# K and V of all batches projected in the filling part and fetched back from DRAM in the steps

**Profiler page.** How to read it: one execution, slowest core, us unless ns; L and a number is a source line. 1 busy time by engine, 2 the same in 40 slices (tenths; PEclk the granted TensorE clock), 3 DMA queues, 4 the chain that set the end, 5 groups by cost and what they waited for, 6 DMA issues and landing times.

```text
span 719.7 us, 10875 instructions
## 1 busy us (share of the span) xinstructions
PE 693.0 (96%) x3708; PEld 562.1 (78%) x3708; DVE 481.6 (67%) x815; ACT 380.9 (53%) x783; POOL 222.5 (31%) x186
## 2 busy tenths in 40 slices
PE   4779999999999999999999999999999999999996
PEld 3467887878788787888878788787878878787786
DVE  5674776857577684757768476775747768574834
ACT  5656463656546365563636556364664635565331
POOL 2833313333231333323233331333323133330300
PEclk9699999999999999999999999999999999999999
DMA  8120040402104040220404003040310404020011
GB/s 326 39 73 1 14 145 15 146 1 87 71 14 144 1 155 2 68 89 14 144 0 139 19 29 129 14 144 0 104 53 14 144 14 145 1 87 1 17 57 58
DMA packets 20835, 48.83 MB, mean 68 GB/s; under 512 B 2768, under 2 KB 8016, under 8 KB 18640
## 3 DMA queue, kind: packets, MB, share of 16 engines
q1 hardware_dynamic: 20384, 47.81, 19.9%
q10 hardware_dynamic: 432, 0.77, 0.3%
HBM read 31.79 MB, written 16.78 MB: 67 GB/s over the span
## 4 chain that ended last, share of the span: by engine, by line
PE 93%; DVE 4%; ACT 1%; DMA 1%; issue 0%; SPq 0%; DVEq 0%
PE late L693 17%; PE late L695 17%; PE late L694 17%; PE late L856 8%; PE early L776 4%; PE early L757 4%; PE early L693 3%; PE early L695 3%; PE early L694 3%; PE evens L786 2%; PE odds L693 2%; PE odds L695 2%; PE odds L786 2%; PE odds L694 2%; PE evens L716 2%; PE early L724 2%
## 5 line engine op out<-in xcount | busy, mean ns | idle before, releaser
L313 POOL TENSOR_TENSOR xT_lo<-xT,xT_hi 128x512 fp32r<-128x512 f32 x60 | 75.5, 1289 | 224.5 <-DVE xT_hi L530 224.5
L338 POOL TENSOR_TENSOR x1T_lo<-x1T,x1T_hi 128x512 fp32r<-128x512 f32 x64 | 82.8, 1326 | 163.4 <-ACT x1T_hi L449 163.4
L693 PE MATMUL late<-x1T_hi,w1T_hi 128*128 128x512 f32 x256 | 102.5, 400 | 0.0
L694 PE MATMUL late<-x1T_lo,w1T_hi 128*128 128x512 f32 x256 | 101.1, 395 | 0.0
L695 PE MATMUL late<-x1T_hi,w1T_lo 128*128 128x512 f32 x256 | 100.8, 394 | 0.0
L693 PE MATMUL late<-hT_hi,w2T_hi 128*128 128x512 f32 (+1 forms) x248 | 98.8, 398 | 0.0
L695 PE MATMUL late<-hT_hi,w2T_lo 128*128 128x512 f32 (+1 forms) x248 | 97.4, 393 | 0.0
L694 PE MATMUL late<-hT_lo,w2T_hi 128*128 128x512 f32 (+1 forms) x248 | 96.9, 391 | 0.0
L541 DVE TENSOR_TENSOR hT_lo<-hT,hT_hi 128x512 fp32r<-128x512 f32 x64 | 43.9, 686 | 74.9 <-ACT hT_hi L405 74.9
L404 ACT ACTIVATE hT<-late,b 128x512 f32<-128x512 f32 x64 | 44.0, 687 | 93.4 <-PE late L695 92.9
L547 DVE SCALAR_TENSOR_TENSOR x2T<-late,b,x1T 128x512 f32<-128x512 f32 (+1 forms) x62 | 44.6, 719 | 57.5 <-PE late L695 57.5
(11 more groups left out here) (139 smaller groups left out, 1345.0 us busy)
## 6 DMA issues: line engine op xcount, KB each, us to landing
outT_dram<-outT SPq DMA_DIRECT2D x64, 256.0 KB, 2.2
xT<-xT_dram SPq DMA_DIRECT2D x15, 1024.0 KB, 6.7
late_keysT<-ctxT_dram SPq DMA_DIRECT2D x16, 240.0 KB, 2.6
keys<-ctx_dram SPq DMA_DIRECT2D x16, 240.0 KB, 3.5
early_keysT<-ctxT_dram SPq DMA_DIRECT2D x15, 240.0 KB, 3.4
xT<-xT_dram SPq DMA_DIRECT2D x4, 256.0 KB, 7.3
x2T<-w1T_dram SPq DMA_DIRECT2D x1, 1024.0 KB, 8.4
outT<-w2T_dram SPq DMA_DIRECT2D x1, 1024.0 KB, 10.3
```

The source lines that it names most:

```text
L313: nc.gpsimd.tensor_tensor(xT_lo[:, c, :], xT[p][:, c, :], xT_hi[:, c, :].bitcast(fp32), SUB).then_inc(x_split, 1)
L338: nc.gpsimd.tensor_tensor(x1T_lo[:, c, :], x1T[:, c, :], x1T_hi[:, c, :].bitcast(fp32), SUB).then_inc(x1_split, 1)
L693: nc.tensor.matmul(out, w_hi, m_hi, start=first and n == 0, stop=False)
L694: nc.tensor.matmul(out, w_hi, m_lo, start=False, stop=False)
```

**Old kernel.**

| what | value |
|---|---|
| median of 3 runs | 723.04 us |
| the profiled execution's own time | 721.52 us |
| span in its profile | 719.7 us |
| PE busy | 693.0 us (96%) |
| DVE busy | 481.6 us (67%) |
| ACT busy | 380.9 us (53%) |
| POOL busy | 222.5 us (31%) |
| chain that ended last | PE 93%, DVE 4%, ACT 1%, DMA 1% |
| mean DMA rate over the span | 68 GB/s |

**Reference program.**

```python
Qh = (Q @ W_q).reshape(b, lq, H, DK)
Kh = (K @ W_k).reshape(b, lk, H, DK)      # K and V are both the context, 120 rows a batch
Vh = (V @ W_v).reshape(b, lk, H, DV)
scores = jnp.einsum('bqhd,bkhd->bhqk', Qh, Kh) * scale
attn = jax.nn.softmax(scores, axis=-1)
ctx = jnp.einsum('bhqk,bkhd->bqhd', attn, Vh).reshape(b, lq, H * DV)
X = Q + ctx @ W_o
h = jax.nn.relu(X @ w1.T + b1)
x2 = h @ w2.T + b2 + X
# second layer, on x2 and the context rows themselves
weights = jax.nn.softmax(jnp.einsum('brd,bfd->brf', x2, context), axis=-1)
out = x2 + jnp.einsum('brf,bfd->brd', weights, context)
```

**Modification.** The first batch's K and V are projected as before. K and V of batches 1 to 15 are projected in the fill, in groups of four, four, four and three batches. The context of a group is loaded into buffers that are not yet in use; K of a group goes through one copy and V through four strided copies into other such buffers, and from there into two DRAM tensors. Each step then fetches K (32 x 480) and V (120 x 256) of one batch; K is rounded and split by one instruction each instead of four, and V comes with its columns of ones, without a copy. The products of K and V leave the steps, and the Q products that stood around them are divided anew: one chunk before the late transposes and two behind them. In the fill the loads of the second weight matrix and its rounding move back.

```diff
+GROUPS = [range(1, 5), range(5, 9), range(9, 13), range(13, 16)]
...
+        k_raw = early_keysT
...
+        k_kept = nc.dram_tensor("k_kept", (BATCHES, PROJ, KEYS), fp32, kind="Internal").ap()
+        v_kept = nc.dram_tensor("v_kept", (BATCHES, KEYS, HEADS * PAIR_ROWS), fp32, kind="Internal").ap()
+        keys_home = [[x1T[:, i, 0:CHUNKS * KEYS] for i in range(4)],
+                     [t[:, 0:CHUNKS * KEYS] for t in (even_numer, even_sum, swapped_sum, inv_sum)],
+                     [x1T[:, 2, 0:CHUNKS * KEYS], x1T[:, 3, 0:CHUNKS * KEYS],
+                      late_probs[:, :, :].rearrange("p t k -> p (t k)"), late_norm[:, :, :].rearrange("p t k -> p (t k)")],
+                     [hT[:, 0, 0:CHUNKS * KEYS], hT[:, 1, 0:CHUNKS * KEYS], late_keysT[:, :, :].rearrange("p c k -> p (c k)")]]
+        k_home = [attnT[:, 0:CHUNKS * KEYS], x1T[:, 0, 0:CHUNKS * KEYS], x1T[:, 1, 0:CHUNKS * KEYS],
+                  late_probs[:, :, :].rearrange("p t k -> p (t k)")]
+        v_home = [[keys[0][:, :], keys[1][:, :]], [x2T[0:KEYS, 0, :], x2T[0:KEYS, 1, :]],
+                  [x2T[0:KEYS, 2, :], x2T[0:KEYS, 3, :]], [outT[0:KEYS, 0, :], outT[0:KEYS, 1, :]]]
...
-            def load_early_keysT(b):
-                sp.dma_start(early_keysT[:, :, :], ctxT_d[bass.ds(b, 1)].rearrange("o p c k -> p (o c) k")).then_inc(early_keysT_loaded, 16)
+            def load_group(g, members):
+                for i in members:
+                    sp.dma_start(keys_home[g][i], ctxT_d[GROUPS[g][i]].rearrange("p c k -> p (c k)")).then_inc(group_loaded[g], 16)
+            def keep_k(g):
+                sp.wait_ge(group_k_copied, g + 1)
+                size = len(GROUPS[g])
+                sp.dma_start(k_kept[GROUPS[g].start:GROUPS[g].stop].rearrange("b r k -> r b k"),
+                             k_home[g][:, 0:size * KEYS].rearrange("r (b k) -> r b k", k=KEYS)).then_inc(group_k_kept[g], 16)
+            def keep_v(g):
+                for j in range(2):
+                    sp.wait_ge(group_v_copied, 2 * g + j + 1)
+                    members = GROUPS[g][2 * j:2 * j + 2]
+                    sp.dma_start(v_kept[members.start:members.stop].rearrange("b k c -> k b c"),
+                                 v_home[g][j][:, 0:len(members) * HEADS * PAIR_ROWS].rearrange("k (b c) -> k b c", c=HEADS * PAIR_ROWS)
+                                 ).then_inc(group_v_kept[g], 16)
+            def load_k(n):
+                sp.wait_ge(k_built, 2 * n)
+                sp.dma_start(k_raw[0:PAIR_ROWS, :, :], k_kept[bass.ds(n, 1)].rearrange("o (pair r) k -> r (o pair) k", r=PAIR_ROWS)).then_inc(k_loaded, 16)
+            def load_v(n):
+                sp.wait_ge(pv_mm, 2 * n)
+                sp.dma_start(v_ones[:, :, :], v_kept[bass.ds(n, 1)].rearrange("o k (h c) -> k (o h) c", h=HEADS)).then_inc(v_loaded, 16)
...
+            load_group(0, range(4))
             sp.dma_start(w1T[:, :, :], w1T_d).then_inc(w1_loaded, 16)
-            sp.dma_start(w2T[:, :, :], w2T_d).then_inc(w2_loaded, 16)
+            load_group(1, range(4))
             load_x(1, 1)
-            sp.wait_ge(v_mm, 1)
-            load_early_keysT(1)
-            load_late_keysT(0)
+            sp.dma_start(w2T[:, :, :], w2T_d).then_inc(w2_loaded, 16)
+            load_group(2, range(2, 4))
+            load_group(3, range(3))
+            keep_k(0)
+            sp.wait_ge(group_v_mm, 1)
+            load_group(2, range(2))
+            keep_v(0)
+            sp.wait_ge(group_k_kept[0], 16)
+            load_k(1)
+            keep_k(1)
+            keep_v(1)
+            sp.wait_ge(group_v_kept[0], 32)
+            load_v(1)
+            keep_k(2)
+            keep_v(2)
+            sp.wait_ge(group_v_kept[0], 32)
             load_keys(0, 0)
             load_keys(1, 1)
+            keep_k(3)
+            keep_v(3)
+            load_late_keysT(0)
+            for g in range(1, len(GROUPS)):
+                sp.wait_ge(group_k_kept[g], 16)
+                sp.wait_ge(group_v_kept[g], 32)
...
-                    sp.wait_ge(v_mm, b + 2)
-                    load_early_keysT(b + 2)
                     sp.wait_ge(x1_done, CHUNKS * b + CHUNKS)
                     load_x(b + 2, p)
+                    load_k(b + 2)
+                    load_v(b + 2)
...
+                    for g in (1, 2):
+                        for j in range(2):
+                            nc.gpsimd.memset(v_home[g][j], 1.0).then_inc(group_ones_set, 1)
...
                     pool.wait_ge(w2_split, CHUNKS)
+                    for j in range(2):
+                        nc.gpsimd.memset(v_home[3][j], 1.0).then_inc(group_ones_set, 1)
...
                     pool.wait_ge(keys_split, b + 1)
+                if not has_late:
+                    build_k(a + 1)
                 if has_early:
                     for c in range(CHUNKS):
                         pool.wait_ge(x1_rounded, CHUNKS * a + c + 1)
                         nc.gpsimd.tensor_tensor(x1T_lo[:, c, :], x1T[:, c, :], x1T_hi[:, c, :].bitcast(fp32), SUB).then_inc(x1_split, 1)
                     pool.wait_ge(x1_split, CHUNKS * (a + 1))
-                if has_early and has_next:
+                if has_early and has_next and has_late:
                     build_k(a + 1)
...
-            def copy_v(n, first_batch=False):
-                act.wait_ge(v_mm, n + 1)
-                if not first_batch:
-                    act.wait_ge(pv_mm, 2 * n)
-                bank = late[0] if first_batch else early[0]
-                halves = bank[0:KEYS, 0:PROJ].rearrange("k (pair odd d) -> k pair odd d", odd=2, d=HEAD_DIM)
+            def round_k(n):
+                act.wait_ge(k_loaded, 16 * n)
+                nc.scalar.copy(k_parts[0:PAIR_ROWS, :, :], k_raw[0:PAIR_ROWS, :, :]).then_inc(k_rounded, 1)
+            def copy_first_v():
+                act.wait_ge(v_mm, 1)
+                halves = late[1][0:KEYS, 0:PROJ].rearrange("k (pair odd d) -> k pair odd d", odd=2, d=HEAD_DIM)
                 pairs = v_ones[:, :, :].rearrange("k (pair odd) c -> k pair odd c", odd=2)
                 nc.scalar.copy(pairs[:, :, 0, 0:HEAD_DIM], halves[:, :, 0, :])
                 nc.scalar.copy(pairs[:, :, 1, HEAD_DIM:2 * HEAD_DIM], halves[:, :, 1, :]).then_inc(v_copied, 1)
+            def copy_group_k(g):
+                act.wait_ge(group_k_mm, g + 1)
+                if g == 1:
+                    act.wait_ge(group_v_mm, 1)
+                if g == 3:
+                    act.wait_ge(group_v_mm, 3)
+                width = len(GROUPS[g]) * KEYS
+                nc.scalar.copy(k_home[g][:, 0:width], late[0][:, 0:width]).then_inc(group_k_copied, 1)
+            def copy_group_v(g):
+                act.wait_ge(group_v_mm, g + 1)
+                act.wait_ge(group_ones_set, 2 * g + 2)
+                for j in range(2):
+                    size = len(GROUPS[g][2 * j:2 * j + 2])
+                    halves = late[1][0:KEYS, 2 * j * PROJ:(2 * j + size) * PROJ].rearrange("k (pair odd d) -> k pair odd d", odd=2, d=HEAD_DIM)
+                    pairs = v_home[g][j][:, 0:size * HEADS * PAIR_ROWS].rearrange("k (pair odd c) -> k pair odd c", odd=2, c=PAIR_ROWS)
+                    nc.scalar.copy(pairs[:, :, 0, 0:HEAD_DIM], halves[:, :, 0, :])
+                    nc.scalar.copy(pairs[:, :, 1, HEAD_DIM:2 * HEAD_DIM], halves[:, :, 1, :]).then_inc(group_v_copied, 1)
+            def round_w2(c):
+                if c == 0:
+                    act.wait_ge(w2_loaded, 16)
+                nc.scalar.copy(w2T_hi[:, c, :], w2T[:, c, :]).then_inc(w2_rounded, 1)
...
+            round_first_k()
             stack_q(0)
-            copy_v(0, first_batch=True)
+            copy_first_v()
+            copy_group_k(0)
...
-            act.wait_ge(w2_loaded, 16)
-            for c in range(CHUNKS):
-                nc.scalar.copy(w2T_hi[:, c, :], w2T[:, c, :]).then_inc(w2_rounded, 1)
+            copy_group_v(0)
...
-                    for i in range(HEADS):
+                    for i in range(4):
+                        exp(i)
+                    if not has_late:
+                        copy_group_k(1)
+                    for i in range(4, HEADS):
                         exp(i)
                     part_evens()
+                if not has_late:
+                    copy_group_v(1)
+                    for c in range(CHUNKS):
+                        round_w2(c)
+                    copy_group_k(2)
...
+                if not has_late:
+                    round_k(a + 1)
+                    stack_q(a + 1)
+                    copy_group_v(2)
+                    copy_group_k(3)
...
-                if has_next:
+                if not has_late:
+                    copy_group_v(3)
+                if has_next and has_late:
                     round_k(a + 1)
-                    copy_v(a + 1)
                     stack_q(a + 1)
...
                 dve.wait_ge(k_rounded, n + 1)
```

(141 more changed lines are left out.)

**Effect.** New time over old: 1.0133, so slower.

The changed kernel takes 732.62 us (median of four runs, 732.3 to 734.66), the kernel before 723.63 us beside it. The ratio is 1.0133, with a 95% interval of 1.0113 to 1.0152: it is slower, by 1.3%.

A forecast was written before the change was run, and what follows sets the result against it. TensorE was taken to set the loop's pace. From 723.0 us: 23.5 less in the steps, 10 more in the fill, 3 more for late probabilities, 1.3 less for a Q stack wait, giving 711 us, range 705.5 to 717.5.

The forecast's parts named there:

- What limits the loop and what leaves it: In the loop: TensorE sets the pace; fourteen steps each lose 1.68 us of K and V matmuls, -23.5 us.
- The fill: Before the loop: takes on the same K and V work, 13.5 us of it covered by idle time, growing about 10 us.
- a wait that vanishes: First full step: TensorE no longer waits 1.3 us for its Q stack, -1.3 us.
- The forecast's strongest rival: Fill and steps: fill covers nothing (+23.5 us), wait in steps grows (+7 us), 729 us; slower by over 0.5% given 0.03.
- its serial fill: In the rival's fill: a serial chain of copies, stores and bank hand-overs that covers nothing, +23.5 us.
- the wait of 0.5 us for the late probabilities: In the rival's steps: the wait before the output products grows to 0.5 us, +7 us.
- The late probabilities: In the steps: without K and V as cover, a wait of about 0.2 us opens before the output products, +3 us.

**Why the prediction was wrong.**

**The main cause.** The change made VectorE's split of K read and write SBUF only, and left it late in each step, in the middle of GpSimd's work on the low part of x1. The subtraction then takes 1.16 us where it takes 0.65 alone, and the copy 1.40 us where it takes 0.40. VectorE adds the batch's output only behind them, and TensorE, which needs the bank that this empties, waits 1.14 us in each of fourteen steps, 16.0 us in all. With the same work but the two instructions run 7.6 us earlier in the step, at a place where GpSimd is idle, the kernel took 707.28 us instead of 732.62. With the larger part of GpSimd's work on x1 left out and VectorE's program unchanged it took 711.5 us. So it is the overlap, not the amount of work.

**What limits the loop and what leaves it: right.** The forecast said that TensorE sets the pace, that K and V cost 1.68 us a step, and that taking them out shortens the step unless a wait opens. A step before took 42.58 us; with the split of K moved out of GpSimd's way it took 41.12 us. That is 1.46 us less, 1.68 minus the small wait below.

**The fill: right in kind, over-estimated.** The forecast was 10 us for a longer fill, less 1.3 us for a wait that vanishes, so +8.7. By the transposes of the maxima in the first full step (57.59 us before, 63.69 after), which mark a fixed place in every step, it was +6.1 us. Of some 23.5 us of added products 17.4 thus disappeared into idle and slow time, where the forecast had 13.5 and 1.3. TensorE was busy in nearly all of the longer fill, at a granted clock of 1.00, where 0.74 was granted before. The loads of the groups, the stores to DRAM and the copies held nothing up: no wait of TensorE in the changed kernel's trace names them. The forecast's strongest rival, 729 us, comes near the measured time by luck: its serial fill did not come, nor did the wait of 0.5 us for the late probabilities on which it also rested.

**The late probabilities: right.** The forecast was a wait of about 0.2 us in front of the output products, because two chunks of Q cover less time than three chunks and V did. From the first Q product behind the transposes to the first output product the changed kernel takes 134.66 - 133.01 = 1.65 us, where two of the three chunks that took 128.94 - 126.76 = 2.18 us before would take 1.45: 0.2 us.

**The step that failed.** The forecast followed the gap in front of the output products, and stopped there. Its sum has no term for VectorE's new split of K, which stands in front of the output additions and so in front of TensorE's up products: its cost was put at nothing, without a reason. It measured 1.5 us a step: 42.89 us, against 41.40 with the larger part of GpSimd's x1 work left out. In fourteen steps that is 21 us, about the whole distance from the 711 us of the forecast to 732.62. The rows of the kernel before showed how near the split stood to the pace:

```profile
125.69 5.19 POOL L338 TENSOR_TENSOR x1T_lo<-x1T,x1T_hi 128x512 fp32r<-128x512 f32 x4 [10.49 <-ACT x1T_hi L449]
...
129.63 1.16 DVE L507 TENSOR_TENSOR k_parts<-evens,k_parts 32x120 fp32r<-32x120 f32 x4 [1.28 <-ACT k_parts L350]
...
130.28 0.40 PE L695 MATMUL late<-late_probsT_hi,keys_lo 120*128 120x512 f32 x1
...
130.81 0.40 DVE L509 COPY k_parts<-k_parts 32x480 f32<-32x480 f32 x1
...
131.24 1.29 DVE L605 TENSOR_TENSOR outT<-late,x2T 128x512 f32<-128x512 f32 x2
...
132.61 0.39 PE L693 MATMUL late<-x1T_hi,w1T_hi 128*128 128x512 f32 x1
```

The first output addition began at 131.24 us, right behind the end of the split of K at 131.21, though its product had started its last pass at 130.28: the split of K, not the product, released it. The addition was over at about 131.9, and TensorE needed the bank at 132.61, so 0.7 us were spare. After the change less was left. With most of GpSimd's x1 work left out and the split in its place, the first addition was over at 134.28 + 0.69 = 134.97 us and TensorE took the bank at 135.31: 0.34 us. GpSimd's work lengthens the split by 0.51 + 1.00 = 1.51 us; less the 0.34, that is 1.17, and the wait measured 1.14.

The forecast did not ask where the new split's operands lie and who runs beside it. Before, the four subtractions each read K from PSUM and took 0.28 us while GpSimd was at work (129.63 to 130.79, GpSimd 125.69 to 130.88), and the one copy within SBUF began at 130.81, when GpSimd was just about done, and took 0.40. The kernel before escaped the hold because its copy within SBUF came just as GpSimd ended.

The Trainium skill states this mechanism: "SBUF — State Buffer", section "Who interferes with whom", says that VectorE's second pair of SBUF ports is shared with GpSimd as an exclusive lock, that a copy in a two-port mode contends for it, as does an instruction with two SBUF inputs against a GpSimd instruction that reads SBUF, and that whoever comes second is fully blocked until the other's instruction is done. The runs agree: 0.65 and 0.40 us with GpSimd idle, 1.16 and 1.40 us beside it, and the output additions, with one input in PSUM, 1.29 us for two in both cases. The runs show the hold; that it is this port is the page's account, and in which mode the copy ran no run here shows.

**What the position alone cost.** With most of GpSimd's x1 work left out but the split still in front of the output additions a step took 41.40 us, with the split moved as well 41.12 us. Position is worth 0.28 us a step, some 4 us of the time, which the fill, 2.6 us shorter than forecast, hid in part; the overlap is worth 42.89 - 41.40 = 1.49 us a step, some 21 us. That is more than TensorE's named wait of 1.14 us, because VectorE splits Q for the next batch behind the output additions. The first ranking product on that stack starts 35.41 us behind the mark of its step in the changed kernel (142.01 - 106.60) and 33.90 us with most of GpSimd's x1 work left out (138.25 - 104.35): the whole 1.51 us of the hold arrives there.

**What the sums leave over.** Between the two profiled executions lie 732.9 - 719.7 = 13.2 us: 6.1 in the fill, 4.4 in the fourteen steps, and 2.7 behind the last of those marks. The timed medians differ by 9.0 us. The 2.7 us are mostly not the change's: the granted clock in the last 42.9 us was 0.89, where it was 1.00 in the last 44.7 us before. The kernel with the copy on ScalarE, at a mean clock of 1.0, took 65.8 us for that last part, as the kernel before did.

**What to carry to other kernels.**

Before taking work off the pacing engine, find every wait that it still just escapes: look at what released the consumer of its banks, and at how much time was left. When data that came from PSUM starts to come from SBUF, check which of VectorE's instructions now have all their operands there, and what GpSimd runs at that moment. An instruction that takes far longer in the steps than in the fill, at the same shape, may be held by another engine; move it to where that engine is idle before judging the change as a whole.

**What the runs showed of the hardware that was not expected.**

- A held instruction shows no idle time in front of it; the hold is inside its listed duration (0.40 us became 1.40 us, busy time and all). Only the spread of one line's durations gives it away (399/1401/1409 ns).
- A small instruction is held by a large one until that ends: VectorE's copy of 32 x 480 began at 136.61, GpSimd's instruction of 128 x 512 ended at 137.75, and the copy ended 0.26 us behind it.
- The two engines took turns. VectorE's subtraction began at 135.44, GpSimd's third x1 instruction ended at 136.08 and the subtraction at 136.60. GpSimd's fourth then took 1.71 us, where its median is 1.29, and ended at 137.75. So GpSimd pays too: its four x1 instructions took 5.63 us with the collision and 5.22 us without.
- TensorE was granted full clock from 13.3 us to the end of the fill once its gaps were filled (1.00 where it was 0.74), so 23.5 us of added products made it only 6.1 us longer.
